# Second expert FFN of batches 0 and 1 routed as one group of 39 tiles, with a reworked beginning and a sooner gather of batch 1

## The chip, the cores and the metric

The kernel runs on 1 core of a Trainium2 chip. The metric is the device time of one execution in microseconds (us); the time given is the median of 3 runs. The engines of the core are TensorE (PE, matmuls; PEld is its weight load), VectorE (DVE), ScalarE (ACT), GpSimd (POOL) and SyncE (SP). DMAs are issued here from the queues of SP (plain ones) and of GpSimd (indirect ones). The engines run their own instruction streams in order and meet only through semaphores.

## What is computed

Four batches of 1024 tokens of 128 floats go through a layer norm and a mixture-of-experts FFN, a layer norm and a causal attention with one head, and a second norm and FFN with the same weights. The reference, cut to what matters:

```python
def ffn(x):                                   # x: (tokens, 128)
    scores = x @ router                       # 8 experts
    topv, topi = top_k(scores, 2)             # every token goes to two experts
    gates = sigmoid(topv)                     # 0 for the other experts
    for e in range(8):                        # the chosen tokens only, in the kernel
        rows = x * gates[:, e]
        out += (silu(rows @ w_in[e]) * (rows @ w_swiglu[e])) @ w_out[e]
    return out + (silu(x @ w_in_sh.T) * (x @ w_swiglu_sh.T)) @ w_out_sh.T   # shared expert

x = x + 0.5 * ffn(layernorm(x))
x = x + attention(layernorm(x))
x = x + 0.5 * ffn(layernorm(x))
```

## The kernel before

**Units and tiles.** One FFN of one batch is a unit: units 0 to 3 are the first FFNs of batches 0 to 3, units 4 to 7 the second ones. A unit has 8 shared tiles (128 tokens each through the shared expert) and 23 routed tiles. For the routed ones the 2048 pairs of token and expert are sorted by expert into slots in DRAM, and each expert's slots are filled up to whole tiles of 128: 2048 / 128 + 7 = 23 tiles always do (`SLOT_TILES`). `TILES` (L112 to L122) is the order of all 248 tiles: shared 0, shared 1, routed 0, routed 1, shared 2, attention 0, routed 2, shared 3, attention 1, routed 3, shared 4, attention 2, routed 4, shared 5, attention 3, routed 5, 6, 7, shared 6, 7. `ATTN_AT` says at which tile each attention stands: 70, 101, 132, 163.

**The tile loop.** Step g starts tile g. Each step has four slots: LOW, PRODUCTS (the input matmuls of tile g, L822 to L824; the silu on ACT, L749; the product with the second half on VectorE, L1287), RESULTS (the output matmuls of tile g - 3, L960) and TURN (transposes of the hidden rows of tile g - 1, L981, and of the token rows of tile g + 2, L976). So tile 140's rows are transposed in step 138.

**Side work.** Everything else is laid between the steps by hand. `SIDES` (L163 to L185) gives a start step, a kind, a unit or batch and a speed; the lists `ROUTE_PARTS` and `ATTN_IN_PARTS` give the position of each part in slots (4 to a step), divided by the speed. ROUTE is the norm, the scores, the top two, the gates and the slots of a unit; ATTN_IN is the norm, q, k and v of a batch; COMBINE adds a unit's gathered rows to the batch, in four adds (L1273), the last two of which wait for the second half of the gather. Every engine gets its instructions in this one order: what stands behind a waiting instruction on its engine waits too.

**Rows through DRAM.** When a unit's slots are known, GpSimd scatters its scaled rows with 16 indirect DMAs (`scatter`, L634); SP loads them back in chunks of 4 tiles (`load`, L550); the results go to `yb`, and SP stores them in two halves (`store_slots`, L559); when both halves have landed, GpSimd gathers them with 16 indirect DMAs (`gather`, L647). GpSimd's order is written out: scatter 0, 1, gather 0, scatter 2, 3, gather 1, 2, scatter 4, gather 3, scatter 5, gather 4, scatter 6, 7, gather 5, 6, 7. SP's queue is in order as well: the store of an output batch (`store_out`) waits for that batch's last COMBINE. Before the first use of the two slot buffers SP clears them with zeros (`clear`, L586).

**The beginning.** Unit 0's norm and routing stand alone ahead of the tile loop or beside its first tiles; unit 1's norm writes the same buffer `ln` and waits until unit 0's rows are scaled. The rank matmuls (L870) count the pairs of each expert and need the running counts `so_far` of VectorE (L1174).

Of the kernel before, what the change touches and what calls it, by code (L numbers as in the profile page):

```python
# [23 lines left out]
P = 128  # L24
D = 128
F = 256
E = 8
K = 2
# [3 lines left out]
SLOT_TILES = S * K // P + E - 1  # L32
FC = F // P
CHUNK = 4
CHUNKS = -(-SLOT_TILES // CHUNK)
XS_BUFS = 2
STORE_CUT = SLOT_TILES // 2 + 1
# [32 lines left out]
SLOTS = 4  # L70
LOW, PRODUCTS, RESULTS, TURN = range(SLOTS)
# [11 lines left out]
    (12, "newton", 3), (13, "newton", 4), (14, "newton", 5), (15, "newton", 6), (16, "newton", 7),  # L83
    (17, "newton", 8), (18, "mean", 0), (20, "ln", 0), (22, "ln", 1), (24, "ln", 2), (26, "ln", 3),
    (28, "ln", 4), (30, "ln", 5), (32, "ln", 6), (32, "transpose", 0), (34, "ln", 7), (35, "high", 0),
    (38, "low", 0), (42, "transpose", 1), (42, "score", 0), (43, "score", 1), (44.5, "high", 1),
    (48, "low", 1), (52.5, "score", 2), (53, "score", 3), (54, "score_hi", 0), (55, "score_add", 0),
    (56, "top", 0), (57, "top", 1), (58, "top_at", 0), (59, "top_at", 1), (60, "expert", 0),
    (61, "onehot", 0), (62, "member", 0), (63, "prefix", 0), (63, "gate_fix", 0), (64, "gate_in", 0),
    (64, "gate_silu", 0), (65, "gate_inv", 0), (68, "rank", 0), (70, "count_up", 0), (71, "gate", 0),  # L90
    (72, "tiles", 0), (73, "tiles_f", 0), (73, "scale", 0), (74, "ends", 0), (75, "starts", 0),
    (75, "scale", 1), (76, "start_slots", 0), (77, "slot_rank", 0), (77, "scale", 2), (78, "picked", 0),
    (79, "slot_sum", 0), (79, "scale", 3), (80, "slots", 0), (81, "owner_cmp", 0), (82, "owner_sum", 0),
    (83, "owner", 0)]
# [4 lines left out]
    (12, "newton", 3), (13, "newton", 4), (14, "newton", 5), (15, "newton", 6), (16, "newton", 7),  # L99
    (17, "newton", 8), (18, "mean", 0), (20, "ln", 0), (22, "ln", 1), (24, "ln", 2), (26, "ln", 3),  # L100
    (28, "ln", 4), (30, "ln", 5), (32, "ln", 6), (33, "ln", 7), (34, "transpose", 0), (35, "high", 0),
    (42, "transpose", 1), (45, "high", 1), (45, "qk", 0), (48, "qk_out", 0), (49, "qk_low", 0),
    (50, "qk", 1), (53, "qk_out", 1), (54, "qk_low", 1), (55, "qk", 2), (58, "qk_out", 2),
# [5 lines left out]
         WEIGHTS: [(4 * e, "split", e) for e in range(E)]}  # L109
LAST = 2 * UNITS - 1  # L110


def make_tiles():


    shared = [[(u, SHARED, t) for t in range(T)] for u in range(LAST + 1)]
    routed = [[(u, EXPERT, j) for j in range(SLOT_TILES)] for u in range(LAST + 1)]
    return sum([shared[0], shared[1], routed[0], routed[1], shared[2], routed[2], shared[3], routed[3], 
                shared[4], routed[4], shared[5], routed[5], routed[6], routed[7], shared[6], shared[7]], [])
# [5 lines left out]
def expert_no(g):  # L125

    u, kind, j = TILES[g]
    return u * SLOT_TILES + j


def tile_of_expert(n):
    return TILES.index((n // SLOT_TILES, EXPERT, n % SLOT_TILES))

# [19 lines left out]
def last_routed(u):  # L153
    return TILES.index((u, EXPERT, SLOT_TILES - 1))


def routed_next(u):
    return u >= 0 and last_routed(u) + 1 < len(TILES) and TILES[last_routed(u) + 1][1] == EXPERT


ATTN_AT = (70, 101, 132, 163)
# [9 lines left out]
         (57.5, COMBINE, 0, 1, "whole"),  # L171
# [3 lines left out]
         (80.5, ROUTE, 4, 1.1, "whole"),  # L175
# [16 lines left out]
def program():  # L192
# [30 lines left out]
    def side(start, kind, u, speed=1, parts=None):  # L223
        return start, speed, kind, u, PARTS[kind] if parts is None else parts
# [12 lines left out]
    sets = {"whole": None, "rest": rest, "turning": turning, "chosen": sorted(chosen, key=lambda p: p[0])}  # L237
# [42 lines left out]
def build(nc, x_d, wqkv_d, bqkv_d, router_d, win_sh_d, wout_sh_d, wsw_sh_d, win_d, wsw_d, wout_d, out_d):  # L280
    x_tiles = x_d.rearrange("b (t p) d -> p (b t) d", p=P)
    out_tiles = out_d.rearrange("b (t p) d -> p (b t) d", p=P)
    slots_d = [nc.dram_tensor(f"slots{i}", [SLOT_TILES * P, D], F32, kind="Internal").ap() for i in range(2)]
    y_d = [nc.dram_tensor(f"slot_out{i}", [SLOT_TILES * P, D], F32, kind="Internal").ap() for i in range(2)]

    with ExitStack() as ctx:
# [22 lines left out]
        iota_j = sb("iota_j", [P, SLOT_TILES])  # L309
        ones_e = sb("ones_e", [P, E])  # L310
# [22 lines left out]
        count_i = sb("count_i", [P, E], I32)  # L333
        tiles_i = sb("tiles_i", [P, E], I32)
        tiles_f = sb("tiles_f", [P, E])
        tiles_end = sb("tiles_end", [P, E])
        tiles_start = sb("tiles_start", [P, E])
# [3 lines left out]
        slots = [sb(f"slot{i}", [P, K, T], I32) for i in range(3)]  # L341
        owner_cmp = sb("owner_cmp", [1, SLOT_TILES, E], BF16)
        owner_f = sb("owner_f", [1, SLOT_TILES])
        owner = [sb(f"owner{i}", [1, SLOT_TILES], I32) for i in range(3)]
# [10 lines left out]
        yb = sb("yb", [P, SLOT_TILES, D])  # L355
# [16 lines left out]
        zeros = yb_words[:, SMALL * P:SMALL * P + T * D]  # L372
# [4 lines left out]
        x_in = [sem(f"x_in{b}") for b in range(UNITS)]  # L377
# [103 lines left out]
        def chunk_end(q):  # L481

            u, c = divmod(q, CHUNKS)
            return u * SLOT_TILES + min(SLOT_TILES, (c + 1) * CHUNK)
# [41 lines left out]
        def ln_of(kind):  # L526
            return ln if kind == ROUTE else ln_att

        def wait_ln_used(eng, n):

            same = [m for m in range(n) if NORMS[m][0] == NORMS[n][0]]
            if same:
                eng.wait_ge(lnT_ps, 2 * (same[-1] + 1))
                if NORMS[n][0] == ROUTE:
                    eng.wait_ge(xg_done, 2 * K * len(same))
# [5 lines left out]
        def _(sp):  # L541
            def load(u, c):

                q, n = u * CHUNKS + c, min(CHUNK, SLOT_TILES - c * CHUNK)
                if c == 0:
                    sp.wait_ge(scattered[u % 2], 16 * K * T * (u // 2 + 1))
# [3 lines left out]
                sp.dma_start(xs[q % XS_BUFS][:, 0:n, :], slots_d[u % 2][c * CHUNK * P:(c * CHUNK + n) * P, :]  # L550
                             .rearrange("(k p) d -> p k d", p=P)).then_inc(xs_in[q % XS_BUFS], 16)

            def store_slots(u):
                if u >= 2:
                    for h in range(2):
                        sp.wait_ge(gathered[u % 2][h], 16 * K * T // 2 * (u // 2))
                for c, (j0, j1) in enumerate(((0, STORE_CUT), (STORE_CUT, SLOT_TILES))):
                    sp.wait_ge(y_done, SLOT_TILES * u + j1)
                    sp.dma_start(y_d[u % 2][j0 * P:j1 * P, :].rearrange("(t p) d -> p t d", p=P), yb[:, j0:j1, :]  # L559
                                 ).then_inc(y_stored[u % 2][c], 16)  # L560
# [7 lines left out]
            sp.dma_start(x[:, 0:T, :], x_tiles[:, 0:T, :]).then_inc(x_in[0], 16)  # L568
# [14 lines left out]
            def clear(i):  # L583
                for j in range(0, SLOT_TILES, T):
                    n = min(T, SLOT_TILES - j)
# [5 lines left out]
            clear(0)  # L591
# [9 lines left out]
            clear(1)  # L601

            for u in range(LAST + 1):
                for c in range(XS_BUFS if routed_next(u - 1) else 0, CHUNKS):
                    load(u, c)
# [750 lines left out]
```

## Time and profile before

| | |
|---|---|
| runs | 594.39, 592.19, 590.93 us; median 592.19 |
| the profiled execution | 593.21 us; its span, from the first to the last instruction, 591.5 us |
| tiles | 248: 184 routed, 64 shared |
| granted TensorE clock, mean over the span | 0.967 |

The chain that ended last is for the most part TensorE's (45% of the span); VectorE has 9% of it, GpSimd's gathers 4%. The profile gives for each instruction its start and duration, and for each idle time of an engine the instruction that ended it. Stages are given in us from the start of the span. `silu` (L749) runs once for each tile, so its starts show the pace of the tiles; the activation of tile g comes a little after the PRODUCTS of step g.

### The profile page before, as it was taken

The page shows a single profiled execution, that of the slowest core. Times are in us where ns is not written, and L with a number is a line of the kernel's source. Part 1 is how long each engine was busy: PE and PEld are TensorE (multiplying, and loading weights), DVE is VectorE, ACT ScalarE, POOL GpSimd, SP SyncE. Part 2 cuts the span into 40 slices and gives each one's busy share as a digit, 9 for nine tenths or more (in the row PEclk, how much of TensorE's full clock was granted, in tenths as well). Part 3 has the DMA queues.
Part 4 walks back from the last instruction along what each step waited for, and adds up shares of the span by engine and source line. Part 5 has one row for each costly group of instructions (what it writes and reads, how often), then busy time and mean ns, then how long its engine had stood idle before and what let it go on. Part 6 is the DMA issues. An engine that isn't in the chain of part 4 may idle for free.

```text
span 591.5 us, 11837 instructions
## 1 busy us (share of the span) xinstructions
PE 510.8 (86%) x3441; PEld 446.7 (76%) x3441; DVE 378.4 (64%) x1487; ACT 340.2 (58%) x1032; POOL 252.4 (43%) x275
## 2 busy tenths in 40 slices
PE   3676998998998699888999798998898989989990
PEld 2665786886787588777879687888686979879990
DVE  4877859678654576764775856586748584445462
ACT  4142575765555377455676355875456768867630
POOL 2054540177777100077500277300577017767164
PEclk9979999999999699999899999999999999999995
DMA  7932222433411112221220322220412135284152
GB/s 223 323 94 72 68 67 63 127 86 103 139 54 50 37 37 68 72 59 54 82 85 2 99 54 69 63 68 1 116 55 87 39 95 154 84 236 113 50 142 73
DMA packets 76556, 52.68 MB, mean 89 GB/s; under 512 B 5968, under 2 KB 72400, under 8 KB 76496
## 3 DMA queue, kind: packets, MB, share of 16 engines
q1 hardware_dynamic: 68304, 35.14, 20.9%
q0 software_dynamic: 8192, 16.79, 9.6%
q8 instruction: 31, 0.51, 0.4%
q14 instruction: 29, 0.24, 0.1%
HBM read 26.35 MB, written 25.56 MB: 88 GB/s over the span
## 4 chain that ended last, share of the span: by engine, by line
PE 45%; DVE 9%; issue 7%; POOL 4%; ACT 2%; DMA 2%; POOLq 0%; DVEq 0%; ACTq 0%
PE ps L960 10%; PE ps L822 7%; PE ps L823 6%; PE ps L824 6%; POOL gath L647 4%; PE ps L981 4%; PE ps L1028 3%; PE ps L1016 2%; PE ps L976 2%; PE ps L886 2%; DVE x L1273 1%; PE ps L849 1%; DVE xg L1193 1%; PE ps L893 1%; DVE top_at L1149 1%
## 5 line engine op out<-in xcount | busy, mean ns | idle before, releaser
L647 POOL DMA_INDIRECT gath<-slot_out,slot x128 | 123.8, 967 | 229.0 <-issue 197.5
L634 POOL DMA_INDIRECT slots<-xg,slot x128 | 125.3, 979 | 103.6 <-DVE slot L1247 65.5
L749 ACT ACTIVATE silu<-ps 128x256 f32<-128x256 f32 x248 | 95.5, 385 | 99.3 <-PE ps L824 98.6
L960 PEld LDWEIGHTS ps<-weights_out,hidT 128*128 128x128 f32 x736 | 109.1, 193 | 18.5 <-issue 5.4
L960 PE MATMUL ps<-weights_out,hidT 128*128 x736 | 114.4, 279 | 1.3 <-issue 0.9
L1287 DVE TENSOR_TENSOR hid<-silu,ps 128x256 f32<-128x256 f32 x184 | 76.8, 418 | 39.2 <-ACT silu L749 35.8
L822 PE MATMUL ps<-weights,rowsT_hi 128*128 x184 | 90.1, 490 | 11.2 <-DVE rowsT_lo L1062 11.0
L1062 DVE TENSOR_TENSOR rowsT_lo<-ps,rowsT_hi 128x128 fp32r<-128x128 f32 x184 | 53.1, 288 | 62.4 <-ACT rowsT_hi L771 61.5
L769 ACT COPY hidT<-ps 128x256 f32<-128x256 f32 x184 | 68.7, 373 | 28.9 <-PE ps L981 23.1
L981 PE MATMUL ps<-ident,hid 128*128 128x128 f32 x368 | 71.7, 277 | 8.3 <-DVE hid L1287 8.2
L823 PE MATMUL ps<-weights,rowsT_lo 128*128 x184 | 73.3, 398 | 0.0
L824 PE MATMUL ps<-weights,rowsT_hi 128*128 x184 | 73.2, 398 | 0.0
L757 ACT ACTIVATE yb<-ps 128x128 f32<-128x128 f32 x184 | 51.2, 278 | 19.3 <-PE ps L960 12.7
L771 ACT CAST rowsT_hi<-ps 128x128 fp32r<-128x128 f32 x184 | 50.4, 274 | 15.1 <-PE ps L976 15.1
L981 PEld LDWEIGHTS ps<-ident,hid 128*128 128x128 f32 x368 | 45.9, 142 | 14.8 <-DVE hid L1287 13.0
L976 PE MATMUL ps<-ident,xs 128*128 128x128 f32 x184 | 51.3, 279 | 5.2 <-DMA xs<-slots 5.1
L822 PEld LDWEIGHTS ps<-weights,rowsT_hi 128*128 128x128 f32 x184 | 35.5, 193 | 18.9 <-issue 18.0
L822 PE MATMUL ps<-lnT_hi,weights 128*128 128x256 f32 x128 | 44.8, 350 | 5.7 <-DVE wide L1287 5.7
L960 PE MATMUL ps<-weights_out,wide 128*128 128x128 f32 x256 | 42.3, 291 | 2.7 <-DVE x L1295 2.5
L824 PEld LDWEIGHTS ps<-weights,rowsT_hi 128*128 128x128 f32 x184 | 35.1, 191 | 8.3
L1287 DVE TENSOR_TENSOR wide<-silu,ps 128x256 f32<-128x256 f32 x64 | 26.7, 417 | 21.9 <-ACT silu L749 11.4
L960 PEld LDWEIGHTS ps<-weights_out,wide 128*128 128x128 f32 x256 | 36.8, 204 | 4.5 <-DVE x L1295 3.3
(130 smaller groups left out, 961.2 us busy)
## 6 DMA issues: line engine op xcount, KB each, us to landing
xs<-slots SPq DMA_DIRECT2D x40, 256.0 KB
slot_out<-yb SPq DMA_DIRECT2D x8, 768.0 KB, 4.2
slot_out<-yb SPq DMA_DIRECT2D x8, 704.0 KB, 4.5
x<-in_L_attn_x SPq DMA_DIRECT2D x4, 512.0 KB, 6.8
slots<-yb SPq DMA_DIRECT2D x4, 512.0 KB, 6.8
slots<-xg,slot POOLq DMA_INDIRECT x128
gath<-slot_out,slot POOLq DMA_INDIRECT x128, 2.5
out<-x SPq DMA_DIRECT2D x8, 256.0 KB
```

Of the source, the lines that this page charges most:

```text
L634: nc.gpsimd.indirect_dma_start(out=slots_d[u % 2][:, :], out_offset=bass.IndirectOffsetOnAxis(ap=slots[u % 3][:, k, t:t + 1], axis=0), in_ ...
L647: nc.gpsimd.indirect_dma_start(out=gath[:, u % 2, t, k, :], out_offset=None, in_=y_d[u % 2][:, :], in_offset=bass.IndirectOffsetOnAxis(ap= ...
L749: nc.scalar.activation(silu[:, i % 2, :], ps[:, MID_BANK + i % 2, 0:F], ACT.Silu).then_inc(silu_done, 1)
L769: nc.scalar.copy(hidT[:, n % TURNED_BUFS, :], turn_bank(n, 0, F)).then_inc(hidT_done, 1)
L822: nc.tensor.matmul(out, w_hi, m_hi, start=start, stop=False)
L823: nc.tensor.matmul(out, w_lo, m_hi, start=False, stop=False)
L824: return nc.tensor.matmul(out, w_hi, m_lo, start=False, stop=stop)
L960: last = nc.tensor.matmul(y_of(g), hidden_of(g, c), out_weights_of(g, c), start=c == 0, stop=c == FC - 1)
L976: last = nc.tensor.transpose(ps[:, TURN_BANK + n % 2, F:F + P], xs[q % XS_BUFS][:, j % CHUNK, :], ident[:])
L981: last = nc.tensor.transpose(ps[:, TURN_BANK + n % 2, c * P:(c + 1) * P], hid[:, hidden % 2, c * P:(c + 1) * P], ident[:])
L1062: return nc.vector.tensor_tensor(out, whole, high.bitcast(F32), ALU.subtract)
L1287: nc.vector.tensor_tensor(to, silu[:, i % 2, :], ps[:, MID_BANK + i % 2, F:2 * F], ALU.mult).then_inc(hid_done, 1)
```

## The change

**The joint group.** Units 4 and 5, the second FFNs of batches 0 and 1, share one set of slots: 2 x 2048 / 128 + 7 = 39 routed tiles in place of 2 x 23 = 46, so there are 241 tiles. The first 8 tiles of the group hold only whole tiles of unit 4 and are known when unit 4 is routed; the other 31 need unit 5's counts too, and their rows wait for both scatters. VectorE gets the instructions that place unit 4's remainder and unit 5's pairs behind those 8 tiles (`PAIR_RANKS`). 28 tiles of the group stand ahead of attention 3 and shared 5, 11 behind. Attention 3 is at tile 160, and the sides of batches 2 and 3 are moved. Buffers for slots are six in place of three. The slot buffers hold 39 tiles; SP clears the further 16 tiles of both behind the loads of unit 0.

**GpSimd's order.** Gather 1 goes ahead of scatter 3; gather 4 goes behind scatter 6 and 7.

**The beginning.** x of batch 0 is loaded in two halves; TensorE runs 48 and 28 filler matmuls around the first transposes; three copies of the attention weights on ACT come later; unit 1's norm is written to `ln_att` in place of `ln`; the zeros are a piece of `prob` in place of `yb`.

**Parts.** Some parts of ROUTE and ATTN_IN move by half a slot to two slots; the rank matmuls of a ROUTE from position 68 to 70, and the parts behind them by as much or less.

```diff
-SLOT_TILES = S * K // P + E - 1
+GROUPS = ((0,), (1,), (2,), (3,), (4, 5), (6,), (7,))
+GROUP_OF = {u: n for n, units in enumerate(GROUPS) for u in units}
+SLOT_TILES = [len(units) * S * K // P + E - 1 for units in GROUPS]
+MOST_TILES = max(SLOT_TILES)
+FIRST = 8
+SLOT_BUFS = 6
...
+BUSY_AT_FIRST, BUSY_FOR_NORM, BUSY_FOR_RANK = 48, 28, 0
...
-    (64, "gate_silu", 0), (65, "gate_inv", 0), (68, "rank", 0), (70, "count_up", 0), (71, "gate", 0),
...
+    (64, "gate_silu", 0), (65, "gate_inv", 0), (70, "rank", 0)]
...
+SINGLE_RANKS = [
+    (70, "count_up", 0), (71, "gate", 0), (72, "tiles", 0), (72, "scale", 0), (72, "tiles_f", 0),
+    (73, "ends", 0), (74, "starts", 0), (74, "scale", 1), (75, "start_slots", 0), (76, "slot_rank", 0),
+    (77, "picked", 0), (78, "scale", 2), (78, "scale", 3), (78, "slot_sum", 0), (79, "slots", 0),
+    (82, "owner_cmp", 0), (86, "owner_sum", 0), (87, "owner", 0)]
+PAIR_RANKS = [
+    (70, "count_up", 0), (71, "gate", 0), (72, "tiles", 0), (73, "tiles_f", 0), (74, "scale", 0),
+    (74, "parts", 0), (74, "base", 0), (75, "ends", 0), (75, "limit", 0), (75, "scale", 1),
+    (75, "starts", 0), (75, "over", 0), (78, "start_slots", 0), (78, "scale", 2), (79, "base_up", 0),
+    (83, "jump", 0), (83, "scale", 3), (84, "jump_rest", 0), (84, "slot_rank", 0), (85, "over_jump", 0),
+    (86, "slot_jump", 0), (87, "picked", 0), (88, "slot_sum", 0), (93, "slots", 0), (94, "owner_cmp", 0),
+    (95, "owner_sum", 0), (96, "wrap", 0), (97.5, "owner", 0)]
...
-                shared[4], routed[4], shared[5], routed[5], routed[6], routed[7], shared[6], shared[7]], [])
+                shared[4], routed[4][0:28], shared[5], routed[4][28:], routed[5], routed[6], shared[6], 
+                shared[7]], [])
...
-ATTN_AT = (70, 101, 132, 163)
+ATTN_AT = (70, 101, 132, 160)
...
-         (57.5, COMBINE, 0, 1, "whole"),
+         (57, COMBINE, 0, 1, "whole"),
...
-         (80.5, ROUTE, 4, 1.1, "whole"),
+         (79.5, ROUTE, 4, 1.1, "whole"),
...
-         (132, COMBINE, 3, 1, "whole"),
-         (134, ATTN_IN, 3, 1.2, "whole"),
-         (144.5, ROUTE, 6, 1.3, "whole"),
-         (163, COMBINE, 4, 1, "whole"),
-         (165, ROUTE, 7, 1, "whole"),
-         (222.5, COMBINE, 5, 1, "whole"),
-         (244, COMBINE, 6, 1, "whole"))
+         (133, ROUTE, 6, 1.1, "whole"),
+         (141, COMBINE, 3, 1, "whole"),
+         (143, ATTN_IN, 3, 1.2, "whole"),
+         (160.5, ROUTE, 7, 1.1, "whole"),
+         (200, COMBINE, 4, 1, "whole"),
+         (222, COMBINE, 5, 0.7, "whole"),
+         (238, COMBINE, 6, 1, "whole"))
...
+        def in_ln_att(kind, u):
+
+            return kind == ATTN_IN or u == 1
...
+                for m, u in enumerate(GROUPS[n]):
+                    if c == m * FIRST // CHUNK:
+                        sp.wait_ge(scattered[u % 2], 16 * K * T * (u // 2 + 1))
...
+                if n == 0:
+                    for i in range(2):
+                        clear(i, SLOT_TILES[i], MOST_TILES)
...
             scatter(2)
+            gather(1)
             scatter(3)
-            gather(1)
             gather(2)
             scatter(4)
             gather(3)
             scatter(5)
-            gather(4)
             scatter(6)
             scatter(7)
+            gather(4)
             gather(5)
...
+            def keep_busy(n):
+
+                for _ in range(n):
+                    nc.tensor.matmul(ps[:, TURN_BANK + 1, 0:P], ones[:], ones[:], start=True, stop=True)
+
             def setup():
+                pe.wait_ge(pool_chain, 1)
+                keep_busy(BUSY_AT_FIRST)
...
+                keep_busy(BUSY_FOR_NORM)
...
-                    if j == 0:
-                        pe.wait_ge(owner_done, u + 1)
+                    if j in (0, FIRST):
+                        pe.wait_ge(owner_done, units_before(u, j))
```

## Rows read from the trace of the kernel before

**Rows 1.** the page: engine, busy us (share), instructions

```profile
PE 510.8 (86%) x3441; PEld 446.7 (76%) x3441; DVE 378.4 (64%) x1487; ACT 340.2 (58%) x1032; POOL 252.4 (43%) x275
```

**Rows 2.** silu activations of two stretches: count, duration (ns), first and last start (us)

```profile
L749 ACT ACTIVATE silu<-ps x18: 383/383/387, 489.4 to 514.5; 128x256 f32<-128x256 f32 x18
...
L749 ACT ACTIVATE silu<-ps x14: 383/383/384, 558.5 to 573.4; 128x256 f32<-128x256 f32 x14
```

**Rows 3.** the same view, four stretches, from tiles 132, 163, 70 and 101 on

```profile
L749 ACT ACTIVATE silu<-ps x31: 366/383/431, 363.5 to 420.8; 128x256 f32<-128x256 f32 x31
...
L749 ACT ACTIVATE silu<-ps x24: 366/383/420, 445.8 to 485.7; 128x256 f32<-128x256 f32 x24
...
L749 ACT ACTIVATE silu<-ps x6: 383/383/403, 189.9 to 205.3; 128x256 f32<-128x256 f32 x6
...
L749 ACT ACTIVATE silu<-ps x6: 383/384/403, 279.2 to 288.2; 128x256 f32<-128x256 f32 x6
```

**Rows 4.** stages: window, its us, busy us by engine, clock, DMA share

```profile
363.90:378.80 14.90, 13.07 (x83) 10.80 (x83) 12.81 (x55) 10.36 (x37) 8.75 (x10) 1.00 0.26 80
407.50:420.80 13.30, 9.29 (x78) 8.71 (x77) 11.80 (x61) 3.86 (x13) 1.93 (x2) 1.00 0.37 99
```

**Rows 5.** waits of the whole span: who for whom, us, times, longest

```profile
DVE x L1273 <- DMA gath<-slot_out,slot: 13.2, 2, 7.9
PE ps L870 <- DVE so_far L1174: 12.0, 6, 4.5
```

**Rows 6.** GpSimd's issues: gathers 1, 3, scatters 5, 7, gathers 5, 7

```profile
L647 POOL DMA_INDIRECT gath<-slot_out,slot x16: 940/944/1148, 175.4 to 194.4; - x16
...
L647 POOL DMA_INDIRECT gath<-slot_out,slot x16: 940/944/1182, 334.8 to 353.8; - x16
...
L634 POOL DMA_INDIRECT slots<-xg,slot x16: 954/958/1257, 355.0 to 374.4; - x16
...
L634 POOL DMA_INDIRECT slots<-xg,slot x16: 954/958/962, 485.9 to 504.8; - x16
...
L647 POOL DMA_INDIRECT gath<-slot_out,slot x16: 940/944/974, 506.1 to 524.8; - x16
...
L647 POOL DMA_INDIRECT gath<-slot_out,slot x16: 940/944/1446, 565.0 to 584.8; - x16
```

**Rows 7.** timeline of SP: start us, duration us, instruction

```profile
5.40 4.10 SPq L586 DMA_DIRECT2D slots<-yb  x2
...
152.90 0.36 SPq L559 DMA_DIRECT2D slot_out<-yb  x1
...
329.41 0.36 SPq L559 DMA_DIRECT2D slot_out<-yb  x1
...
560.36 0.36 SPq L559 DMA_DIRECT2D slot_out<-yb  x1
```

**Rows 8.** the page's DMA issues: size, median us from issue to landing

```profile
slot_out<-yb SPq DMA_DIRECT2D x8, 704.0 KB, 4.5
gath<-slot_out,slot POOLq DMA_INDIRECT x128, 2.5
```

**Rows 9.** timeline around two transposes of loaded rows, tiles 16 and 140

```profile
52.83 0.96 POOL L634 DMA_INDIRECT slots<-xg,slot  x1 [0.31 <-issue]
...
55.07 0.91 SPq L550 DMA_DIRECT2D xs<-slots  x2
...
57.98 0.47 PE L976 MATMUL ps<-ident,xs 128*128 128x128 f32 x1 [3.01 <-DMA xs<-slots]
...
373.58 0.27 PE L976 MATMUL ps<-ident,xs 128*128 128x128 f32 x1
```

**Rows 10.** the stage behind the wait for tile 16's rows

```profile
58.00:61.00 3.00, 3.00 (x14) 2.96 (x15) 1.92 (x7) 0.81 (x3) 0.00 (x0) 0.54 0.03 7
```

**Rows 11.** timeline of TensorE: one input matmul of two tiles

```profile
17.77 0.41 PE L823 MATMUL ps<-lnT_hi,weights 128*128 128x256 f32 x1
...
41.65 0.28 PE L823 MATMUL ps<-lnT_hi,weights 128*128 128x256 f32 x1
```

More of the change, by code:

```diff
@@ L481, in chunk_end, with slot_of, units_before @@
         def chunk_end(q):
-            u, c = divmod(q, CHUNKS)
-            return u * SLOT_TILES + min(SLOT_TILES, (c + 1) * CHUNK)
+            n = next(n for n in range(len(GROUPS)) if q < sum(CHUNKS[:n + 1]))
+            return sum(SLOT_TILES[:n]) + min(SLOT_TILES[n], (q - sum(CHUNKS[:n]) + 1) * CHUNK)
+        def slot_of(u, t, k):
+            return slots[u % SLOT_BUFS][:, k, t:t + 1]
+        def units_before(n, j):
+            return GROUPS[n][0] + 1 + (len(GROUPS[n]) == 2 and j >= FIRST)
         def loads_before(q, buf):
@@ L617, in _ @@
                 for c in range(2):
[L618 removed]
+                    sp.wait_ge(y_stored[i][c], 16 * len(range(i, len(GROUPS), 2)))
         @block.gpsimd
@@ L1133, in route_part @@
                 score = top[:, :, 0:K].rearrange("p t k -> p k t")
+                group = GROUP_OF[u]
+                single, first = len(GROUPS[group]) == 1, u == GROUPS[group][0]
+                full, part, fresh = (slice(n * E, (n + 1) * E) for n in range(3))
+                known = slice(0, E if single else 2 * E if first else 3 * E)
                 if what == "score_hi":
@@ new lines, in route_part @@
+                if what == "parts":
+                    ready()
+                    mark(nc.vector.tensor_tensor(tiles_f[:, part], tiles_all[:], tiles_f[:, full], ALU.subtract) if first
+                         else nc.vector.tensor_tensor(tiles_f[:, fresh], tiles_f[:, fresh], tiles_all[:], ALU.subtract))
+                if what == "base" and not first:
+                    mark(nc.vector.scalar_tensor_tensor(slot_base[:], tiles_f[:, full], -float(P), count_f[:],
+                                                        ALU.mult, ALU.add))
@@ L1227, in route_part @@
                 if what == "start_slots":
                     ready()
-                    mark(nc.vector.tensor_scalar(tiles_start[:], tiles_start[:], float(P), None, ALU.mult))
+                    mark(nc.vector.tensor_scalar(tiles_start[:, known], tiles_start[:, known], float(P), None, ALU.mult))
+                if what == "base_up":
+                    ready()
+                    if first:
+                        mark(nc.vector.tensor_copy(slot_base[:], tiles_start[:, full]))
+                    else:
+                        mark(nc.vector.tensor_tensor(slot_base[:], slot_base[:], tiles_start[:, part], ALU.add))
@@ L1230, in route_part @@
+                if what == "over_jump":
+                    ready()
+                    mark(nc.vector.tensor_tensor(over[:], over[:], jump[:].unsqueeze(1).to_broadcast([P, T, E]), ALU.mult))
                 if what == "slot_rank":
```

307 lines of the change are left out of this document (190 added, 117 removed).

## The prediction

> **What bounds the kernel now.** I read four views in this order. The page's first part says that TensorE is the busiest engine, and that it is idle for a seventh of the span [rows 1]. So I looked for the places where TensorE waits, and for what ends each wait.
>
> The second view is the pace of the tiles, by the activation (silu) that each tile has exactly once. Where nothing is mixed in, a routed tile takes (514.5 - 489.4) / 17 = 1.477 us and a shared tile (573.4 - 558.5) / 13 = 1.147 us [rows 2]. That is TensorE's pace. Where routing (ROUTE) and attention input (ATTN_IN) are mixed in, it is slower. From tile 132 to 162 the trace has 57.3 us against 22 x 1.477 + 8 x 1.147 = 41.7 us, and from tile 163 to 186 39.9 against 23 x 1.477 = 34.0 us [rows 3]: 15.6 and 5.9 us go to the mixed-in work. The stages show why: in 407.5 to 420.8 us, with the second half of a ROUTE beside shared tiles, VectorE is busy 11.8 of 13.3 us and TensorE 9.3 [rows 4]. There VectorE is the bound.
>
> The third view, the waits, has two terms of use here: the adds of gathered rows wait 13.2 us for their gathers, and TensorE waits 12.0 us for the counts of a ROUTE before its rank matmuls [rows 5].
>
> The fourth is GpSimd's timeline. Every scatter or gather of a unit is 16 issues, one after the other, some 20 us in all [rows 6], and they go strictly in the order in which they are written. The last gather starts at 565.0 and the span ends at 591.5: from the start of that gather to the end it is 26.5 us, whatever TensorE does.
>
> **The change, part by part.** Times are for the profiled execution (span 591.5, run 593.2 us; the median of the runs, 592.2, is 1.0 below it). I write g138 for step 138 of the tile loop.
>
> (a) Seven tiles go: 7 x 1.477 = -10.3 us.
>
> (b) Unit 1's gather is moved ahead of unit 3's scatter. Now it is issued from 175.4 to 194.4, and the add behind attention 0 waits for it, 13.2 - 7.9 = 5.3 us (the other of the two waits is at the end) [rows 5, 6]. The six tiles from there take 189.9 to 205.3 = 15.4 us; the same six one batch later, whose gather is early, 279.2 to 288.2 = 9.0 [rows 3]: -6.4 us. The store that it reads is issued at 152.9 and lands in 4.5 us [rows 7, 8]; from 157.5 the gather takes 20 us and 2.5 to land, 180 us, ten ahead of the add. What is late next is unit 3's scatter, 20 us later than now, but its rows are read only at tile 101, some 80 us on.
>
> (c) Batch 1's rows are now wanted 23 tiles sooner, at tile 140 in place of 163. Their scatter is queued on GpSimd behind unit 3's gather, which starts when unit 3's results are stored. In the trace of before: that store is issued at 329.4 [rows 7], the gather runs from 334.8, scatter 5 from 355.0, its last issue starts at 374.4 [rows 6] and takes 1.0. From the end of unit 0's last scatter issue (52.8 + 1.0) it was 1.3 us to SP's load and 2.9 more to the transpose [rows 9]. So tile 140 can be transposed at 375.4 + 4.2 = 379.6. TensorE reaches that transpose at 373.6 [rows 9]: +6.0 us. Everything on TensorE is queued behind it, and within a step ACT and VectorE too. After a like wait of 3.0 us the granted clock of 58 to 61 us was 0.54 [rows 9, 10]; that is the lower of the two levels for most of the stage and cost about 3.0 x 0.46 = 1.4 us. Here, where VectorE is often the bound, I take 0.8. Sum +6.8, bounds 4.5 and 8.5. The 10 or so extra VectorE instructions of unit 5, its 31 x 24 comparisons included, are about 3.2 us by the small ones of the trace; they lie ahead of attention 2, and this longer GpSimd path hides them. Without that cover they would cost up to 3.2.
>
> (d) Unit 4's gather is now behind scatter 7 on GpSimd, and its adds are at g200 and g201. Scatter 7 starts at S when unit 7's slots are written, by the plan at g178.5; in the trace the plan says g185, the start is 485.9 and tile 186's activation 485.7 [rows 3, 6], a step behind, so say g179.3. The second half of gather 4 has landed at S + 20.2 (485.9 to 506.1) + 18.7 (506.1 to 524.8) + 0.9 + 2.5 = S + 42.3 [rows 6, 8]. VectorE is at the add after about 21.7 steps, 32.1 us, and 1 us of left-over routing: S + 33.1. It waits 9.2 us, and the product for the next tile is queued behind the add, so TensorE runs dry too; it has some 0.8 us in hand: +8.4. Clock afterwards as in (c), here with TensorE the bound: +1.3. Sum +9.7, bounds 6 and 12. Making that add later would not help: the store of batch 0 that waits for it stands ahead of unit 7's loads on SP.
>
> (e) The same VectorE work lies beside fewer tiles. In g143 to g152 the second half of ROUTE 6 now meets the first half of ATTN_IN 3. From the stages [rows 4]: 11.8 - 7 x 0.70 = 6.9 us and 12.8 - 8.5 x 0.71 - 2.0 (adds) = 4.8 us, with 6.0 us for 8.5 tiles 17.7 busy us, at the 89% of the bound stage 19.9 us, against some 15.2 for TensorE: about +5. Where these pieces lay before it is won back in part (ROUTE 7's lighter half is beside the shared tiles now). I take +3.0, bounds 0 and 6.
>
> (f) Unit 4 has 11 small extra VectorE instructions, at about 0.2 us 2.2 us; it starts one step sooner, which hides half: +1.0, bounds 0 and 2.2. The rank matmuls come 2 / 1.1 = 1.8 slots later, which shortens three waits of 1.5 to 1.8 us among the 12.0 [rows 5]: -1.5, bounds -4 and 0. Four more clears on SP's queue, at some 2 us each (two of them took 4.1 [rows 7]), lie ahead of unit 1's first load, which waits for a buffer anyway: 0, bounds 0 and +2.
>
> (g) The beginning. Unit 0's slots come from one chain on VectorE, and scatter 0, its load and tile 16 follow from it; the split load of x changes little, as the router's load, which VectorE waits for first, moves one issue back. Unit 1's norm no longer makes ACT wait, but that ends in the same wait for scatter 0. A 256-column matmul takes 0.41 us at 17.8 and 0.28 at 41.7 [rows 11], so TensorE's work at 17.8 goes at the lower of its two levels. Only some eight transposes and six products of it are on the chain; 14 x 0.13 = 1.8 us is the most that the filler matmuls can be worth, and TensorE idles again ahead of the rank matmuls: -0.5, bounds -1.8 and +0.5. The Trainium skill, TensorE: Matmul & The Clock Gate, Part 1, says that activity releases the throttle and idling brings it back. If the clock stayed up from the first filler matmul through to tile 2, this term would be -1.8 and the sum 1.3 lower.
>
> Sum: -10.3 - 6.4 + 6.8 + 9.7 + 3.0 + 1.0 - 1.5 - 0.5 = +1.8 us: 593.2 + 1.8 = 595.0, on the median's scale 594.0.
>
> **The rivals.**
> A, faster: the wait at g201 costs nothing, because VectorE gets there later or GpSimd sooner than I think. Then the last gather starts when GpSimd is free, at S + 20.2 + 3 x 20.1 = S + 80.5. TensorE's side would be ready a little sooner: from tile 186 to the last gather, 45 tiles on, it was 565.0 - 485.7 = 79.3 us, the last store at 560.4 included [rows 3, 6, 7], so S + 78.9 for 44.7. GpSimd takes over as the bound, and of the 9.7 us 1.6 stay: 594.0 - 8.1 = 585.9. For it: (d) is a difference of two sums of some 35 us. Against it: both start at the same S, and each is 16 or more like pieces.
> D, faster: the joint group does not starve, as unit 3's store and so scatter 5 come sooner: 594.0 - 6.8 = 587.2. For it: only 6 us are missing. Against it: nothing ahead of that store is changed but (b), which moves both. Both A and D: 579.1.
> B, slower: GpSimd's issues get longer. Their median is 0.94 us, the longest 1.45 [rows 6]. Five groups are on the path now (gather 3, scatter 5, scatter 7, gather 4, the last gather), 80 issues. From one more long issue in ten, 8 x 0.5 = 4 us, this decides; one in four gives 10 us: 598 to 604. The trace has one to three such in a group. The Trainium skill, SBUF — State Buffer, Who interferes with whom, says that a VectorE copy, cast or tensor_scalar in a 2-port mode locks GpSimd out of the port pair by which it writes descriptors. By that rule (e)'s denser VectorE work would make B likelier; with about 0.94 in most issues beside a busy VectorE, the trace bears it out only a little.
>
> **How the numbers follow.** A measurement of this kernel can tell about 0.5% (3.0 us) from no change. Forecast, 0.46: 590 to 598, of which 0.34 lie within 0.5% and 0.12 above 595.2. A 0.16, D 0.10, both 0.04: faster, 0.30. B 0.24, nearly all slower. So faster 0.30, same 0.35, slower 0.35. The range leaves out the both-case, the lower half of A and the top of B: 585 to 601.
>
> **What would show it.** (a) 241 silu activations in place of 248. (b) The six tiles behind attention 0 in about 9 us. (c) A wait of TensorE's transpose on the load of xs at tile 140, 4 to 6 us long. (d) A wait of VectorE's add on a gather, about 9 us, and idle TensorE beside it. (e) A stage of some 20 us in which VectorE is busier than TensorE, between (c) and attention 3. (g) Tile 16 at 61 us as now. The prediction is wrong if (c) or (d) is missing, or if the last gather starts when GpSimd is free rather than when unit 7's results are stored.

## The result, and the profile after

The changed kernel takes 596.4 us (median of 5 runs, 595.65 to 598.19), 1.0065 of the kernel before, with a 95% interval of 1.004 to 1.0089: 0.65%, or 3.9 us, slower. The profiled run took 595.78 us, its span 594.0 against 591.5. The forecast for the median was 594.0 in a range of 585 to 601. Seven tiles fewer brought nothing, as forecast, but some terms of the sum had other sizes, one cost was not in it, and one sentence on what would not help was false.

The page's busy times answer to [rows 1]; every engine has about as much to do as before.

```profile
PE 508.6 (86%) x3447; PEld 441.9 (74%) x3447; DVE 373.7 (63%) x1494; ACT 332.1 (56%) x1004; POOL 254.5 (43%) x275
```

The waits (who for whom, us in total, times, longest) answer to [rows 5]:

```profile
PE ps L1045 <- DMA xs<-slots: 16.7, 4, 5.6
...
DVE x L1413 <- DMA gath<-slot_out,slot: 13.6, 2, 7.4
...
PE ps L937 <- DVE so_far L1249: 2.3, 1, 2.3
```

TensorE's wait for the counts ahead of the rank matmuls has fallen from 12.0 us to 2.3. The adds wait as long as before, 13.6 us, but for another gather. The first line is TensorE's wait for loaded rows: tile 16's, 5.6 us here and 3.0 in the kernel before [rows 9], and three more, below.

The stretches of the silu (count, duration in ns, first and last start) behind attention 0, from tile 132 and from tile 160 on answer to [rows 3]:

```profile
L804 ACT ACTIVATE silu<-ps x6: 383/383/404, 186.5 to 194.7; 128x256 f32<-128x256 f32 x6
...
L804 ACT ACTIVATE silu<-ps x28: 364/383/433, 354.1 to 415.6; 128x256 f32<-128x256 f32 x28
...
L804 ACT ACTIVATE silu<-ps x26: 361/383/417, 440.9 to 482.7; 128x256 f32<-128x256 f32 x26
```

The six tiles behind attention 0 take 8.2 us in place of 15.4. By the silu of single tiles, the kernel is 3.4 us ahead of the kernel before at tile 70, 10.6 at tile 75, 9.4 at tile 132 (363.5 against 354.1), and from there to the end it takes 239.9 us against 228.0. So 11.9 us are lost behind tile 132, although seven tiles, worth 10.3 us, went there: 22.2 us of new waiting and side work have come in.

Four places hold nearly all of it, as the timeline of the trace after shows (start, duration, instruction; in brackets the idle time before it and what ended it), in order of time:

```profile
363.47 0.96 POOL L685 DMA_INDIRECT slots<-xg,slot  x1 [0.30 <-issue]
365.75 0.91 SPq L594 DMA_DIRECT2D xs<-slots  x2
368.64 0.47 PE L1045 MATMUL ps<-ident,xs 128*128 128x128 f32 x1 [5.56 <-DMA xs<-slots]
...
477.49 0.36 SPq L604 DMA_DIRECT2D slot_out<-yb  x1
477.90 4.41 SPq L594 DMA_DIRECT2D xs<-slots  x2
485.37 0.33 PE L1045 MATMUL ps<-ident,xs 128*128 128x128 f32 x1 [2.30 <-DMA xs<-slots]
...
515.75 0.69 DVE L1413 TENSOR_TENSOR x<-x,gath 128x512 f32<-128x512 f32 x1 [6.18 <-DMA gath<-slot_out,slot]
516.83 0.69 PE L1050 MATMUL ps<-ident,hid 128*128 128x128 f32 x2 [5.61 <-DVE hid L1427]
...
531.87 0.33 PE L1045 MATMUL ps<-ident,xs 128*128 128x128 f32 x1 [3.24 <-DMA xs<-slots]
```

The first is step (c): the last issue of scatter 5, the load, the transpose of tile 140, which waited 5.56 us. The third is step (d): the add behind gather 4 waited 6.18 us on VectorE, and TensorE 5.61 behind it. The second and the fourth are waits for a unit's third load (tile 187 of unit 6, tile 210 of unit 7), 2.30 and 3.24 us; the kernel before has only one like the fourth. The steps with these waits took 8.1, 4.0, 8.7 and 5.3 us by the silu, in place of 1.5, and those right behind the last two 2.8 and 2.7: less the 2.3 us that the load cost before, that is 6.6 + 2.5 + 8.5 + 2.7 = 20.3 of the 22.2. The end behind the last tile is 1.2 us longer (18.0 against 16.8).

The stages (window, its us, busy us by engine, granted clock, DMA share, GB/s) show what else a wait costs:

```profile
362.80:370.90 8.10, 2.54 (x11) 2.06 (x10) 1.36 (x5) 1.55 (x7) 1.32 (x2) 0.65 0.27 81
370.90:381.60 10.70, 10.02 (x69) 9.13 (x69) 7.49 (x22) 7.26 (x25) 0.00 (x0) 0.94 0.10 27
507.70:522.20 14.50, 8.69 (x42) 7.17 (x41) 5.03 (x13) 4.81 (x17) 11.15 (x12) 0.77 0.42 122
```

In the stage with the wait for tile 140 the granted clock was 0.65 on the mean, in the one with the wait for gather 4 0.77, against 1.00 in the stages of [rows 4].

### The profile page after: what moved, and what is told of

It reads as the page before. It is cut to its first block, busy times and chain, and to the rows that moved or that the text cites. A ratio compares the mean times of both kernels' runs of the same rounds, so it can differ in the third digit from the quotient of the medians.

```text
span 594.0 us, 11767 instructions
## 1 busy us (share of the span) xinstructions
PE 508.6 (86%) x3447; PEld 441.9 (74%) x3447; DVE 373.7 (63%) x1494; ACT 332.1 (56%) x1004; POOL 254.5 (43%) x275
## 4 chain that ended last, share of the span: by engine, by line
PE 43%; DVE 15%; POOL 14%; issue 13%; DMA 7%; ACT 5%; SPq 1%; POOLq 0%; ACTq 0%; DVEq 0%
PE ps L1029 8%; POOL gath L699 7%; POOL slots L685 7%; PE ps L879 6%; PE ps L880 5%; PE ps L881 5%; PE ps L1050 4%; PE ps L1097 3%; DMA xs<-slots 3%; PE ps L953 2%; PE ps L1085 2%; DMA slot_out<-yb 2%; PE ps L1045 2%; DVE stats L1157 2%; DVE xg L1268 2%
## 5 line engine op out<-in xcount | busy, mean ns | idle before, releaser
L685 POOL DMA_INDIRECT slots<-xg,slot x128 | 127.6, 997 | 163.8 <-DVE slot L1361 126.0
L804 ACT ACTIVATE silu<-ps 128x256 f32<-128x256 f32 x241 | 92.7, 385 | 98.4 <-PE ps L881 98.0
L1029 PEld LDWEIGHTS ps<-weights_out,hidT 128*128 128x128 f32 x708 | 105.4, 193 | 19.0 <-issue 5.5
L1029 PE MATMUL ps<-weights_out,hidT 128*128 x708 | 110.3, 279 | 1.0 <-issue 0.8
L1427 DVE TENSOR_TENSOR hid<-silu,ps 128x256 f32<-128x256 f32 x177 | 73.8, 417 | 39.2 <-ACT silu L804 36.9
L1131 DVE TENSOR_TENSOR rowsT_lo<-ps,rowsT_hi 128x128 fp32r<-128x128 f32 x177 | 50.8, 287 | 70.6 <-ACT rowsT_hi L826 69.2
L879 PE MATMUL ps<-weights,rowsT_hi 128*128 x177 | 87.1, 492 | 9.4 <-DVE rowsT_lo L1131 8.7
L824 ACT COPY hidT<-ps 128x256 f32<-128x256 f32 x177 | 66.1, 373 | 41.3 <-PE ps L1050 36.1
L881 PE MATMUL ps<-weights,rowsT_hi 128*128 x177 | 71.3, 403 | 0.0
L1045 PE MATMUL ps<-ident,xs 128*128 128x128 f32 x177 | 49.8, 281 | 16.8 <-DMA xs<-slots 16.7
L812 ACT ACTIVATE yb<-ps 128x128 f32<-128x128 f32 x177 | 49.3, 279 | 16.7 <-PE ps L1029 9.4
L879 PEld LDWEIGHTS ps<-weights,rowsT_hi 128*128 128x128 f32 x177 | 34.3, 194 | 17.8 <-issue 16.9
L1045 PEld LDWEIGHTS ps<-ident,xs 128*128 128x128 f32 x177 | 25.6, 145 | 21.0 <-DMA xs<-slots 17.8
L881 PEld LDWEIGHTS ps<-weights,rowsT_hi 128*128 128x128 f32 x177 | 34.0, 192 | 8.2
```

The lines of the kernel that those rows point to most:

```text
L685: nc.gpsimd.indirect_dma_start(out=slots_d[n % 2][0:SLOT_TILES[n] * P, :], out_offset=bass.IndirectOffsetOnAxis(ap=slot_of(u, t, k), axis= ...
L804: nc.scalar.activation(silu[:, i % 2, :], ps[:, MID_BANK + i % 2, 0:F], ACT.Silu).then_inc(silu_done, 1)
L824: nc.scalar.copy(hidT[:, n % TURNED_BUFS, :], turn_bank(n, 0, F)).then_inc(hidT_done, 1)
L879: nc.tensor.matmul(out, w_hi, m_hi, start=start, stop=False)
L881: return nc.tensor.matmul(out, w_hi, m_lo, start=False, stop=stop)
L1029: last = nc.tensor.matmul(y_of(g), hidden_of(g, c), out_weights_of(g, c), start=c == 0, stop=c == FC - 1)
```

## Experiments

Ratios are to the kernel before, each with its 95% interval; 0.01 is 5.9 us. A difference in us is taken from the ratios; by the medians or the spans of the profiled runs it comes out up to 3 us otherwise.

**Gather 1 sooner, alone** (on the kernel before; unit 3's scatter is only put behind it).

```diff
+            gather(1)
             scatter(3)
-            gather(1)
```

> The kernel before with one edit: gather 1 goes ahead of scatter 3 on GpSimd. My step (b): the six tiles behind attention 0 fall from 15.4 to about 9 us, the rest of the kernel keeps its pace, so 592.2 - 6.4 = 585.8 us (584 to 588). Rival: unit 3's scatter, 20 us later, or a later queue takes the gain back before the end; then the six tiles are as short but the time stays at 591 to 593.

Measured: 587.11 us, 0.9887 (0.985 to 0.9925), 6.7 us less. The six tiles took 8.4 us (189.5 to 197.9). Nothing took the gain back.

**The rank matmuls and the parts behind them later, alone** (on the kernel before).

```diff
-    (64, "gate_silu", 0), (65, "gate_inv", 0), (68, "rank", 0), (70, "count_up", 0), (71, "gate", 0),
...
+    (64, "gate_silu", 0), (65, "gate_inv", 0), (70, "rank", 0),
+    (70, "count_up", 0), (71, "gate", 0), (72, "tiles", 0), (72, "scale", 0), (72, "tiles_f", 0),
...
```

> The kernel before with the rank matmuls of a ROUTE at position 70 in place of 68 and the parts behind them as in the changed kernel's list for single units. My step (f): three of the waits of TensorE for the running counts are shortened, -1.5 us, so 590.7. Rival, from the profile after (these waits fell from 12.0 us to 2.3): about 1.5 us for each of five routings on the path, -7.5 us, so 584.7; the scatters behind start later by no more than 2 us.

Measured: 589.29 us, 0.9932 (0.9899 to 0.9964), 4.0 us less. TensorE's waits for the counts fell from 12.0 us to 4.1. The gain is between the two expectations, at the far bound of step (f); by the spans it is 3.0 us (588.5 against 591.5). All the parts in the list move, so the edit does not show what the rank matmuls are worth without the rest.

**Scatter 5 ahead of gather 3.**

```diff
+            scatter(5)
             gather(3)
-            scatter(5)
```

> The changed kernel with scatter 5 ahead of gather 3 on GpSimd. Unit 5's slots are written at 327.4 us in the profile after, so its scatter would run from 327.6 to 347.5, ahead of tile 140. My step (c): the 5.6 us wait of the transpose of tile 140 goes, with the lower clock behind it (7 us together); gather 3 runs from 347.8 to 367.6, and the add of its second half at tile 142 waits some 2 us for it. So 596.4 - 5 = 591.4 (589 to 592). Rival: VectorE, which has the routing of unit 6 and batch 3's attention input to do in this stage, is the bound there, and the wait only covers its work: then -2 us at most, 594.4 to 596.4.

Measured: 589.53 us, 0.992 (0.9892 to 0.9948); from 1.0065 that is 8.6 us less, and 5.7 by the spans (588.3 against 594.0). Tile 140's wait is gone: tile 139's silu comes at 364.9 in place of 370.9. VectorE did not take it back, and at tile 142 nothing waited longer than in the changed kernel. Two waits behind it moved: the one for gather 4 fell from 5.6 us on TensorE to 2.9, as scatter 7 started at 467.6 in place of 474.2, and that for tile 187's load rose from 2.3 to 4.0.

**COMBINE 4 at tile 206; then also batch 0's store behind unit 7's loads.**

```diff
-         (200, COMBINE, 4, 1, "whole"),
+         (206, COMBINE, 4, 1, "whole"),
```

> The changed kernel with COMBINE 4 at tile 206 in place of 200, where the second half of gather 4 has landed. The prediction said that this would not help, since batch 0's store waits for that add ahead of unit 7's loads on SP: 595 to 597. Against it now: of the two stalls the first (8.5 us with the lower clock) goes, and the second, at tile 209 (3.2 us of waiting and the clock, some 5 us together), grows to 7 or 8; then about 596.4 - 5.5 = 591.

Measured: 591.77 us, 0.9969 (0.9935 to 1.0003), 5.7 us less. The step at tile 203 is as short as its neighbours, and the one at tile 209 takes 7.5 us. The prediction's sentence that a later add would not help is false: the second wait grew, but by far less than the first was worth.

```diff
-                if n == len(GROUPS) - 2:
-                    store_out(0)
...
+                if n == len(GROUPS) - 1:
+                    store_out(0)
                 store_slots(n)
```

> The kernel of the run before it (COMBINE 4 at tile 206) and batch 0's store behind unit 7's loads on SP. With the add alone moved, the step at tile 209 took 7.5 us against 1.5. If SP's wait for the add ahead of the loads makes that stall, it falls to some 3 us and the time by 3.5 us more: 1.0065 - 0.0095 - 0.006 = 0.991 of the kernel before, 587. Rival: the load at tile 210 is late because it is queued behind the second half of unit 6's store, which waits for unit 6's last results, and because both are in flight together; then the store of batch 0 is worth 2 us at most, ratio 0.994 to 0.997.

Measured, with both edits: 583.19 us, 0.9851 (0.9823 to 0.9879), 12.7 us less than the changed kernel, more than either expectation. No step from tile 187 to tile 220 takes over 3.2 us. Here the last gather starts as soon as GpSimd is free (gather 6 ends at 553.31):

```profile
553.62 0.94 POOL L699 DMA_INDIRECT gath<-slot_out,slot  x1 [0.30 <-issue]
```

**The third load ahead of the store's second half** (on the changed kernel).

```diff
-                for c in range(XS_BUFS if routed_next(n - 1) else 0, CHUNKS[n]):
+                for c in range(XS_BUFS + 1 if routed_next(n - 1) else 0, CHUNKS[n]):
...
                 for c, (j0, j1) in enumerate(((0, STORE_CUT[n]), (STORE_CUT[n], SLOT_TILES[n]))):
+                    if c == 1 and routed_next(n):
+                        load(n + 1, XS_BUFS)
```

> The changed kernel with one edit: on SP the third load of the following routed unit goes ahead of the second half of a group's store, in place of behind it. The profile after shows waits of TensorE for such a load at tile 187 (2.3 us) and at tile 210 (3.2 us), with a lower clock behind each. If the queue order and the sharing with the store make them, both go: 2.3 + 3.2 and some 2.5 us for the clock, 596.4 - 8 = 588, ratio 0.993. Rival: the buffers (two for four tiles each) come free too late in any case, then the waits stay at 2 us or more and the ratio is 1.002 to 1.007.

Measured: 592.54 us, 0.9997 (0.9983 to 1.0012), 4.0 us less. Both waits for loads are gone, as expected, but the gain is only half of the 8 us expected:

```profile
476.32 0.36 SPq L594 DMA_DIRECT2D xs<-slots  x1
477.78 0.36 SPq L606 DMA_DIRECT2D slot_out<-yb  x1
...
517.43 0.69 PE L1052 MATMUL ps<-ident,hid 128*128 128x128 f32 x2 [7.87 <-DVE hid L1429]
```

The load goes 1.5 us ahead of the store, and tile 187 no longer waits. But scatter 7 starts where it did (474.5 against 474.2), so gather 4 ends where it did, and TensorE waits 7.87 us behind the add in place of 5.61. What was won ahead of a wait whose end another engine sets is lost in that wait.

**Scatter 5 first, COMBINE 4 later and the store later; then with the load ahead too.** The first takes the edits of three runs above, the second all four.

> The changed kernel with scatter 5 ahead of gather 3, COMBINE 4 at tile 206 and batch 0's store behind unit 7's loads. If the three waits are separate, their gains add up: 1.0065 - 0.0145 (measured for the scatter) - 0.0155 = 0.9765 of the kernel before, 578. Rival: the sooner stretch up to attention 3 meets the same GpSimd and SP queues later, as the run with the scatter moved showed a longer wait at tile 187 (4.0 us against 2.3) and a shorter one at the add (2.9 against 5.6); then 3 us of it are lost: 581.

Measured: 579.26 us, 0.9791 (0.9758 to 0.9823), 16.2 us less than the changed kernel. The parts were 8.6 and 12.7, so 5 us are missing. The wait at tile 187 is 2.4 us here, not 4.0, and the last gather starts at 549.56, 0.84 us after gather 6 ends. With the add and the store moved, GpSimd already sets the start of the last gather, so of the sooner scatter 5 only what brings scatter 7 forward can count: it starts at 467.4 here and at 472.5 there, and the span is 4.0 us shorter (577.1 against 581.1).

> All four edits: scatter 5 first, COMBINE 4 at tile 206, batch 0's store behind unit 7's loads, and the third load ahead of the store's second half. Taken one by one they would bring the last store to some 545 us. Theory, rival A of the prediction: GpSimd then is the bound; gathers 4, 5, 6 and 7 follow one another from scatter 7's start (467.6 us in the run with scatter 5 first) + 20.2 + 3 x 20.1 = 548.2, and the last 27.6 us make a span of 576, a time of 578, ratio 0.976. Against it: if the last gather still waits for unit 7's store, the waits on TensorE's side have not all gone, and the ratio is 0.98 or more.

Measured: 578.08 us, 0.9771 (0.9727 to 0.9815); what the fourth edit adds lies within the intervals. GpSimd is the bound. Its issues of scatter 7 and of gathers 4 to 7 (count, shortest, median and longest in ns, first and last start) follow one another without a gap:

```profile
L687 POOL DMA_INDIRECT slots<-xg,slot x16: 954/958/961, 467.7 to 486.7; - x16
...
L701 POOL DMA_INDIRECT gath<-slot_out,slot x16: 940/944/974, 487.9 to 506.7; - x16
...
L701 POOL DMA_INDIRECT gath<-slot_out,slot x16: 940/944/1342, 508.0 to 527.3; - x16
...
L701 POOL DMA_INDIRECT gath<-slot_out,slot x16: 940/944/954, 528.6 to 547.3; - x16
...
L701 POOL DMA_INDIRECT gath<-slot_out,slot x16: 940/944/1426, 548.6 to 567.8; - x16
```

From 467.7 to 548.6 it is 80.9 us where rival A had 80.5, and the span is 575.6 where 576 was expected. So rival A's bound is real, but in the changed kernel it was hidden: there the last gather waited 11.69 us for unit 7's store.

**Without the joint group; then with the two edits on SP** (units 4 and 5 with 23 tiles each; tile order, sides from tile 132 on and gather 4's place as before).

```diff
-GROUPS = ((0,), (1,), (2,), (3,), (4, 5), (6,), (7,))
+GROUPS = tuple((u,) for u in range(8))
...
-ATTN_AT = (70, 101, 132, 160)
+ATTN_AT = (70, 101, 132, 163)
...
             scatter(5)
+            gather(4)
             scatter(6)
             scatter(7)
-            gather(4)
```

> The changed kernel without its joint group: units 4 and 5 again with 23 tiles each, tile order, sides of batches 2 and 3 and GpSimd's place of gather 4 as before; the sooner gather 1, the later rank matmuls and the new beginning stay. Theory: these are worth what they were alone, 0.9887 x 0.9932 = 0.982 of the kernel before, 581.5 us, so that the joint group by itself costs 1.0065 - 0.982 = 2.4%, some 14 us, in spite of its seven tiles fewer. Rival: the joint group saves its tiles and the rest is dearer together than alone; then 0.99 or more, 587.

Measured: 582.52 us, 0.983 (0.9794 to 0.9865). The sooner gather and the later rank matmuls are worth together what they are alone (0.982), and the joint group, with the tile order, the sides and the place of gather 4 that come with it, costs 1.0065 - 0.983, some 14 us.

> The run before it with the two edits on SP: batch 0's store behind unit 7's loads, and the third load ahead of the second half of the store. The kernel before has one stall of this kind, 2.3 us at tile 216, and some 1 us of lower clock: 0.982 - 0.006 = 0.976, 578, about the time of the joint group with all its waits taken away (0.977), with 6 us more of routed tiles but with GpSimd idle ahead of the last gather. Rival: GpSimd's gathers bound this one too; then its last gather starts straight behind gather 6, and the ratio stays at 0.98.

Measured: 580.22 us, 0.9793 (0.9757 to 0.9829). The ratio lies between theory and rival, and against 0.983 the 2 us of the two edits are within the intervals. But the trace decides against the rival: no transpose behind tile 16's waits for a load, and the last gather starts 14.1 us after gather 6 ends, so GpSimd isn't the bound here.

**Without the filler matmuls.**

```diff
-BUSY_AT_FIRST, BUSY_FOR_NORM, BUSY_FOR_RANK = 48, 28, 0
+BUSY_AT_FIRST, BUSY_FOR_NORM, BUSY_FOR_RANK = 0, 0, 0
```

> The changed kernel without its 76 filler matmuls at the beginning. My step (g) gave the whole beginning 0.5 us. In the profile after, the first tile's activation is at 16.0 us in place of 19.1, but tile 16's at 61.7 against 61.6, since both wait for scatter 0. Theory: without the fillers the first tiles are up to 2 us later and the end is the same within 0.15%, ratio 1.005 to 1.008. Rival: the fillers bring unit 0's slots, and with them scatter 0 and tile 16, sooner by 1.8 us: then 1.009 or more.

Measured: 597.85 us, 1.0083 (1.0055 to 1.011); against 1.0065 (1.004 to 1.0089) the two can't be told apart, so this one is inconclusive. In the traces unit 0's slots are written at 30.84 us without the fillers and at 30.59 with them.

**Unit 5's routing a little sooner** (on the run with all four edits). It goes back to a difference between the changed kernel and the one without the joint group: attention 2's stage takes 30.0 us against 26.1. The first row maximum of attention 2 stands on VectorE behind the tail of unit 5's routing; the changed kernel first, then the one without the joint group:

```profile
327.45 0.91 DVE L1370 TENSOR_TENSOR owner_cmp<-tiles_end,iota_j 1x744 bf16<-1x744 f32 x1
328.40 0.92 DVE L1375 TENSOR_REDUCE owner_f<-owner_cmp 1x31 f32<-1x744 bf16 x1
...
329.64 0.27 DVE L1447 TENSOR_REDUCE nbias<-ps 128x1 f32<-128x128 f32 x1
329.95 0.37 ACT L843 ACTIVATE prob<-ps,nbias 128x128 f32<-128x128 f32 x1 [4.25 <-DVE nbias L1447]
```

```profile
324.57 0.33 DVE L1369 TENSOR_TENSOR owner_cmp<-tiles_end,iota_j 1x184 bf16<-1x184 f32 x1
325.36 0.33 DVE L1374 TENSOR_REDUCE owner_f<-owner_cmp 1x23 f32<-1x184 bf16 x1
...
326.33 0.29 DVE L1446 TENSOR_REDUCE nbias<-ps 128x1 f32<-128x128 f32 x1
326.66 0.37 ACT L842 ACTIVATE prob<-ps,nbias 128x128 f32<-128x128 f32 x1 [1.25 <-DVE nbias L1446]
```

```diff
-         (111.5, ROUTE, 5, 1.1, "whole"),
+         (111, ROUTE, 5, 1.2, "whole"),
```

> The kernel with the four edits, and unit 5's routing from tile 111 at speed 1.2 in place of from 111.5 at 1.1, so that its longer tail of small VectorE instructions (place in the joint group, owners of its 31 tiles) ends ahead of attention 2 at tile 132. In the run without the joint group attention 2's stage, from tile 131's activation to tile 132's, takes 26.1 us, with the four edits 30.9; ACT waits 4.25 us for the first row maximum of attention 2, which stands behind that tail on VectorE (profile after). Theory: 3 us of it go, unit 7's scatter and with it GpSimd's five groups to the end start 3 us sooner, 578.1 - 3 = 575, ratio 0.972. Rival: the denser routing costs as much ahead of attention 2, and the ratio stays at 0.977.

Measured: 577.94 us, 0.9733 (0.9702 to 0.9764), by the median as much as with the four edits. The two stages, tile 102 to 131 and attention 2, with the four edits first and then with the routing sooner:

```profile
269.30:323.90 54.60, 51.07 (x343) 43.46 (x343) 41.19 (x179) 34.65 (x113) 9.76 (x11) 1.00 0.25 68
323.90:354.90 31.00, 26.84 (x179) 23.05 (x178) 15.74 (x48) 14.81 (x34) 20.79 (x22) 0.89 0.15 46
```

```profile
269.80:327.80 58.00, 51.72 (x345) 44.03 (x346) 43.49 (x189) 34.48 (x114) 9.71 (x10) 1.00 0.23 66
327.80:354.50 26.70, 24.01 (x178) 20.98 (x176) 13.48 (x37) 14.88 (x33) 20.12 (x21) 1.00 0.17 50
```

Attention 2 is 4.3 us shorter, and the tiles ahead of it 3.4 us longer. The rival held in the trace: the work has only changed its place. Of all kernels here this one, the joint group with four and with three edits, and the one without the joint group and with two edits (0.9733, 0.9771, 0.9791, 0.9793) are the fastest, and their intervals overlap. The best joint group doesn't clearly beat two groups of 23.

## Why the prediction held, and where it did not

**The sum.** It has two halves, and the run without the joint group measures each by itself. What is outside the joint group was put at -6.4 - 1.5 - 0.5 = -8.4 us and measured 0.983, -10.1. The joint group's own steps, (a), (c), (d), (e) and the extra instructions of (f), were put at -10.3 + 6.8 + 9.7 + 3.0 + 1.0 = +10.2 us and measured 13.9. The two misses go against one another, and some 2 us were left. So the closeness of the number is in part luck: by the measurements below, (d), (e) and (f) were put some 5 us too dear, and the waits for the third loads of units 6 and 7, 2.5 us and, beyond what the kernel before has, 2.7 us, were not in the sum at all.

**(a), (b), (c).** The six tiles took 8.2 us for the 9.0 of (b), and alone it was worth 6.7 us for 6.4. The wait of (c) was 5.56 us for 6.0, from GpSimd's last issue to the transpose 4.2 us, as put; the run with scatter 5 first shows that it was on the path. Its cover for unit 5's extra VectorE instructions, 3.2 us at most by the prediction, was real too: they make attention 2's stage 4.0 us longer, which in the changed kernel only shortens the wait. When the wait is taken away, the longer stage stays (31.0 us with the four edits).

**(d): right mechanism, smaller wait, and one false sentence.** The half of gather 4 was there at S + 41.5 (515.75 - 474.22) for S + 42.3. But VectorE came to the add at S + 35.4 (515.75 - 6.18 - 474.22) and not at S + 33.1, a difference of 2.3 us, as much as tile 187 had waited for its load. So the wait was 6.2 us for 9.2, and the two steps cost 8.5 us for 9.7. The step that failed is "Making that add later would not help": I had seen that SP's queue hands the wait on, and not asked by how much. The later add was worth 5.7 us alone and 12.7 with the store out of the way.

**(e), mis-sized.** I put +3.0 us for denser VectorE work. From tile 139 to 159, behind the wait, it is 44.7 us for 20 x 1.477 = 29.5, so 15.2 us of side work against 15.6 in the stretch of before; from tile 160 to 185 41.8 us for 34.3, so 7.5 against 5.9. That makes about +1.2. The stage in which VectorE is the busier engine came, but shorter than the some 20 us that were to show it: from 380.1 to 392.7 us VectorE is busy 11.0 of 12.6 us and TensorE 10.1, and over 381.6 to 402.8 they are equal (18.1 and 18.3).

**(f), mis-sized on both sides.** The rank matmuls were put at -1.5; with the parts behind them, alone, they were worth -4.0: the waits on this line fell by 7.9 us, not by 1.5, and the time by about half of that. Unit 4's extra instructions were put at +1.0; attention 1's stage is 26.4 us against 25.1 without the joint group, +1.3.

**What was not in the sum.** The joint group's results are stored in 1280 and 1216 KB in place of 768 and 704, and unit 6's third load stands behind the second on SP. Issued at 477.9, right behind that store, it lets tile 187's transpose go at 485.37, 7.5 us later; the load of tile 140, with no store ahead, took 2.9 (365.75 to 368.64). With the load ahead of the store the wait is gone. The size of the store counts too: without the joint group the like load is issued at 476.40, right behind a store of 704 KB, and no transpose there waits. The Trainium skill, DMA: Bandwidth & Descriptors, Queues, rings and completion order, says that each DMA engine takes the descriptors of one queue's ring in order; a load that has to pass a whole store agrees with that, and the run with the load ahead too.

**(g) and the rivals.** Tile 16's silu is at 61.7 us for 61.6, as forecast. The fillers do raise the clock: a 256-column matmul of the first tile takes 0.28 us at 15.2, where it takes 0.41 in the kernel before (at 17.8 [rows 11]) and without the fillers (at 16.7). But in 16 to 20 us TensorE is busy only 1.2 of 4.0 us, and from 20.8 on it takes 0.41 again, with a granted clock of 0.66 in 20 to 30 us:

```profile
15.23 0.28 PE L880 MATMUL ps<-lnT_hi,weights 128*128 128x256 f32 x1
...
24.91 0.41 PE L880 MATMUL ps<-lnT_hi,weights 128*128 128x256 f32 x1
```

By the rule of the Trainium skill, TensorE: Matmul & The Clock Gate, Part 1, activity raises the clock and idling lowers it; the rows agree, and the case in which the clock stays up to tile 2 did not come. The raised clock does not always last through the first tile: with the same fillers, in the run with scatter 5 first, the first tile's like matmul takes 0.41 us at 16.3, with a granted clock of 0.50 in 16 to 20 us. (In the traces without fillers the granted clock reads 1.00 there at the same 0.41 us, so at the very start the durations tell the level.) Rival B didn't show: of its five groups scatter 5, scatter 7 and gather 4 have medians of 0.94 to 0.96 us and no long issue, gather 3 has one and the last gather three, as in the kernel before. Rival D is excluded by the wait of 5.56 us. Rival A's price of 80.5 us from scatter 7 to the last gather was right, and it decides only when the waits are gone.

## What to carry to other kernels

Work taken from the bound engine can be worth nothing if the data of what is left comes through a queue that gets no shorter: ask of each moved consumer when its producer's queue reaches it, and of each wait which engine sets its end. A gain ahead of a wait is lost in the wait if another engine sets that end, and waits that follow one another must be taken away together, as with the add and the store behind it. Before a change is given up, try the order of the queues: here one swap on GpSimd, one add moved by six tiles and one store moved on SP made 0.65% slower into 2% faster. Then compare with the kernel without the change under like edits: here the best of each, 0.9733 and 0.9793, have overlapping intervals, so whether the joint group itself is worth anything stays open.

## What was not expected of the hardware

Scatter 0 starts 2 us sooner and ends where it did: 31.07 to 53.52 us after, 33.07 to 53.79 before. Most of the sooner start comes from the moved parts of ROUTE, as with these alone it starts at 31.49. Its issues have a median of 988 ns, with 7 of 16 over 1.05 us, against 958 and 2:

```profile
L685 POOL DMA_INDIRECT slots<-xg,slot x16: 954/988/1501, 31.1 to 52.3; - x16
```

Without the fillers 6 of 16 are that long, so the fillers are not the cause; with the moved parts alone there are 3, and in the other runs with the new beginning 4 to 7. What lengthens them stays open.
